# Exponential on the score banks and a minimum behind it, and another TensorE order, in a small decoder layer

### What is the reference?

```
x = layernorm(x + attn(x))              # linear attention: states = k^T v per head, product of two, q @ state,
                                        # layer norm with gain and bias, @ Wo + bo
x = layernorm(x + xattn(x, ctx, mask))  # 16 heads of 16, 375 context rows:
    scores = clip(q k^T / 4, -100, 100);  scores = where(mask == 0, -inf, scores)
    out = softmax(scores) @ v @ wo + bo
x = layernorm(x + ffn(x))               # 8 experts, the best 2, and a shared expert
```

### What was edited?

The score banks are read by the exponential, into `ex`; VectorE then takes the minimum of `ex` with a bound that is exp(80) where the mask is set and 0 where it isn't, into `pr`. The middle units do this in one instruction of 896 columns instead of two of 448. Score banks are released by the exponential. TensorE's `xb1` work is split and moves to bank 5, behind the states; values, transposes and scores are put in another order.

```diff
-CLIP = 400.0
-MASKED = -4e30
+CLIP = 100.0
+LARGEST = math.exp(CLIP + SHIFT)
@@ scalar
-            key_out(0)
-
             act.wait_ge(l_o1, 16)
             for t in range(CT):
                 nc.scalar.activation(wo1g[:, t, :], wo1[:, t, :], ACT.Copy, ...
+            key_out(0)
             act.wait_ge(a_qTmm, 1)
             nc.scalar.copy(qT[:, :, :], tiled(bank[2][:, 0:CT * S], CT)).then_inc(a_qT, 1)
-            act.wait_ge(a_xb_mm, 1)
-            nc.scalar.copy(xb1[:, :], bank[6][0:S, 0:C]).then_inc(a_xb, 1)
             act.wait_ge(a_outT, 1)
             nc.scalar.copy(oT1[:, :, :], tiled(bank[1][:, 0:CT * S], CT)).then_inc(a_oT1, 1)
+            act.wait_ge(a_xb_mm, 1)
+            nc.scalar.copy(xb1[:, :], bank[5][0:S, 0:C]).then_inc(a_xb, 1)
             key_out(1)
...
             def exponential(u, halves):
-                act.wait_ge(b_clip, 2 * u + halves.stop)
-                nc.scalar.activation(pr[u][:, halves], uc[u][:, halves], ACT.Exp, bias=shift_col[0:KP, :],
-                                     scale=0.25).then_inc(b_exp, 1)
+                act.wait_ge(b_score, u + 1)
+                first_bank = score_at[u % 2]
+                nc.scalar.activation(ex[u][:, halves].rearrange("p n h s -> p n (h s)"),
+                                     banks[0:KP, first_bank + halves.start:first_bank + halves.stop, 0:W], ACT.Exp,
+                                     bias=shift_col[0:KP, :], scale=0.25).then_inc(b_exp, 1)
...
+            attended(1)
             attended_turned(0)
-            attended(1)
             attended_turned(1)
@@ vector
-            nc.vector.tensor_scalar(masked[:, :, :], mask[:, :, :], 0.0, MASKED, ALU.is_equal,
-                                    ALU.mult).then_inc(c_masked, 1)
+            nc.vector.tensor_scalar(bound[:, :, :], mask[:, :, :], 0.0, LARGEST, ALU.not_equal,
+                                    ALU.mult).then_inc(c_bound, 1)
...
-            dve.wait_ge(c_masked, 1)
-            nc.vector.tensor_scalar(bound[:, :, :], masked[:, :, :], CLIP, None, ALU.add).then_inc(c_bound, 1)
...
-            def clip(u, half):
+            def clip(u, halves):
                 kt = u % KT
-                dve.wait_ge(b_score, u + 1)
+                n = halves.stop - halves.start
+                dve.wait_ge(b_exp, parts_to(u, halves.stop - 1))
...
-                nc.vector.scalar_tensor_tensor(
-                    out=uc[u][:, half], in0=tiled(bank[score_at[u % 2] + half][0:KP, 0:W], HG), scalar=-CLIP,
-                    in1=bound[:, kt, :].unsqueeze(1).broadcast_to([KP, HG, S]), op0=ALU.max, op1=ALU.min).then_inc(
-                        b_clip, 1)
+                limit = bound[:, kt, :].unsqueeze(1).broadcast_to([KP, n * HG, S])
+                nc.vector.tensor_tensor(pr[u][:, halves].rearrange("p n h s -> p (n h) s"),
+                                        ex[u][:, halves].rearrange("p n h s -> p (n h) s"), limit,
+                                        ALU.min).then_inc(b_clip, 1)
...
             queries_out(0)
+            queries_out(1)
             for u in range(UNITS):
-                clip(u, 0)
-                clip(u, 1)
-                if u == 0:
-                    queries_out(1)
+                if halved(u):
+                    clip(u, slice(0, 1))
+                    clip(u, slice(1, 2))
+                else:
+                    clip(u, slice(0, 2))
@@ tensor
             add_bias(gated_bank[2][0:S, 0:C], R1_Q, C)
+            pe.wait_ge(c_x_bo, 1)
+            add_tokens(bank[5][0:S, 0:C], x_bo, start=True)
             pe.wait_ge(l_q, 16)
...
             keys(0, 0)
             keys(0, 1).then_inc(k_mm[0], 1)
-            pe.wait_ge(a_y, 2)
-            pe.wait_ge(c_x_bo, 1)
-            add_tokens(bank[6][0:S, 0:C], x_bo, start=True)
-            pe.wait_ge(l_small, 16)
-            pe.wait_ge(l_o1, 16)
-            product(bank[6][0:S, 0:C], lambda t: sm[:, S_LNB + t:S_LNB + t + 1].broadcast_to([P, S]),
-                    lambda t: wo1[:, t, :], start=False).then_inc(a_xb_mm, 1)
...
             last.then_inc(a_outT, 1)
+            pe.wait_ge(l_small, 16)
+            pe.wait_ge(l_o1, 16)
+            product(bank[5][0:S, 0:C], lambda t: sm[:, S_LNB + t:S_LNB + t + 1].broadcast_to([P, S]),
+                    lambda t: wo1[:, t, :], start=False).then_inc(a_xb_mm, 1)
             pe.wait_ge(c_o1c, 1)
...
+            pe.wait_ge(a_xb, 1)
             values(0, 0)
...
                 if u >= 2:
-                    pe.wait_ge(b_clip, 2 * (u - 1))
+                    pe.wait_ge(b_exp, parts_to(u - 2, 1))
...
                 for half in range(2):
-                    pe.wait_ge(b_exp, exps_to(u, half))
+                    pe.wait_ge(b_clip, parts_to(u, half))
...
             score(0)
             score(1)
-            for u in range(2, UNITS):
-                score(u)
-                weigh(u - 2)
+            score(2)
+            score(3)
+            weigh(0)
+            score(4)
+            weigh(1)
+            weigh(2)
+            score(5)
+            weigh(3)
             rows_of(0)
             weigh(UNITS - 2)
...
             add_tokens(bank[1][0:S, 0:C], x1b, start=True)
+            weigh(UNITS - 1)
             columns_of(0)
-            weigh(UNITS - 1)
+            rows_of(1)
             second_output(0)
-            rows_of(1)
-            keep_warm(1, bank[6])
             columns_of(1)
             keep_warm(1, bank[6])
             second_output(1).then_inc(z2_mm, 1)
```

More of the change, by code:

```diff
@@ L1 @@
+import math
 from contextlib import ExitStack
@@ L139, in program @@
         va = sb("va", [KP, KT, H, 2 * D])
-        masked = sb("masked", [KP, KT, S])
         bound = sb("bound", [KP, KT, S])
         qz = sb("qz", [P, CT, HG, S])
-        uc = [sb(f"uc{n}", [KP, 2, HG, S]) for n in range(UNITS)]
+        ex = [sb(f"ex{n}", [KP, 2, HG, S]) for n in range(UNITS)]
         pr = [sb(f"pr{n}", [KP, 2, HG, S]) for n in range(UNITS)]
@@ L188, in program @@
         l_k, l_k2, l_up, l_rows = sems("l_k", 2), sem("l_k2"), sems("l_up", 2), sem("l_rows")
-        c_ones, c_va, c_pad, c_o1g, c_wmean, c_o1c, c_identb, c_masked, c_bound = (
+        c_ones, c_va, c_pad, c_o1g, c_wmean, c_o1c, c_identb, c_bound = (
             sem("c_ones"), sem("c_va"), sem("c_pad"), sem("c_o1g"), sem("c_wmean"),
-            sem("c_o1c"), sem("c_identb"), sem("c_masked"), sem("c_bound"))
+            sem("c_o1c"), sem("c_identb"), sem("c_bound"))
         c_zeros, c_bh, c_bl, c_x_bk, c_wid, c_x_bo, c_x1b = (
@@ L208, in program @@
         x1T_mm, x1T_ready, q_mm, q_out = sem("x1T_mm"), sem("x1T_ready"), sem("q_mm"), sem("q_out")
-        b_score, b_clip, b_exp, b_pv = sem("b_score"), sem("b_clip"), sem("b_exp"), sem("b_pv")
+        b_score, b_exp, b_clip, b_pv = sem("b_score"), sem("b_exp"), sem("b_clip"), sem("b_pv")
         b_oT, b_otr, b_rec, b_ob, b_obTmm, b_obT, z2_mm = (
@@ L230, in halved, with parts_to @@
             return u in (0, UNITS - 1)
-        def exps_to(u, half):
+        def parts_to(u, half):
             whole = sum(2 if halved(v) else 1 for v in range(u))
@@ L835, in score @@
                 if u == 0:
-                    pe.wait_ge(a_xb, 1)
                     pe.wait_ge(c_o1c, 1)
@@ L880, in columns_of @@
                 if t == 0:
-                    pe.wait_ge(b_clip, 2 * (UNITS - 1))
+                    pe.wait_ge(b_exp, parts_to(UNITS - 2, 1))
                 pe.wait_ge(b_ob, t + 1)
```

### What does the profiler show before the change?

How to read it: one execution, slowest core, us unless ns; L and a number is a source line. 1 busy time by engine, 2 the same in 40 slices (tenths; PEclk the granted TensorE clock), 3 DMA queues, 4 the chain that set the end, 5 groups by cost and what they waited for, 6 DMA issues and landing times.

```text
span 57.5 us, 994 instructions; the slowest of 8 cores (55.8 to 57.5 us)
## 1 busy us (share of the span) xinstructions
PE 46.6 (81%) x364; PEld 30.7 (53%) x364; DVE 29.1 (51%) x86; ACT 24.6 (43%) x54; POOL 15.2 (27%) x32
## 2 busy tenths in 40 slices
PE   3966990999999699999798996995959999999000
PEld 1315850875796577495142443751329689996000
DVE  0011065089807937303799888303554996544530
ACT  0090554264454204240277869542024959673000
POOL 6936043273000093830000000000060495000300
PEclk9999999999999999999999999999999999999999
DMA  0788989999999402799999989998200000000002
GB/s 0 181 237 167 291 272 282 328 301 309 285 257 186 73 18 20 93 148 103 139 111 180 172 148 165 168 128 168 54 0 0 0 6 0 0 11 0 0 0 80
DMA packets 4747, 7.30 MB, mean 127 GB/s; under 512 B 311, under 2 KB 3108, under 8 KB 4614
## 3 DMA queue, kind: packets, MB, share of 16 engines
q0 software_dynamic: 2336, 2.88, 36.6%
q1 hardware_dynamic: 2402, 4.34, 25.8%
q10 hardware_dynamic: 4, 0.01, 0.2%
HBM read 10.01 MB, written 0.11 MB: 176 GB/s over the span
## 4 chain that ended last, share of the span: by engine, by line
PE 43%; DMA 14%; issue 13%; DVE 12%; POOL 5%; ACT 5%; SPq 2%; POOLq 1%; DVEq 0%
DMA wq<-in_w_q 14%; PE bank L687 8%; PE bank L849 5%; DVE uc L590 5%; POOL xs L324 5%; PE bank L750 5%; PE bank L811 5%; PE bank L740 3%; PE bank L865 3%; PE bank L695 3%; PE bank L888 2%; ACT pr L395 2%; PE bank L775 2%; PE bank L756 2%; PE bank L701 1%
## 5 line engine op out<-in xcount | busy, mean ns | idle before, releaser
L294 POOL TENSOR_TENSOR rstds<-var_eps,neg_half 112x1 f32<-112x1 f32 x4 | 2.3, 566 | 30.2 <-DVE var_eps L551 30.2
L395 ACT ACTIVATE pr<-uc,shift_col 125x448 f32<-125x448 f32 (+1 forms) x8 | 6.6, 852 | 4.6 <-DVE uc L590 4.5
L590 DVE SCALAR_TENSOR_TENSOR uc<-bank,bound 125x448 f32<-125x448 f32 x12 | 6.8, 616 | 2.0 <-PE bank L849 1.9
L849 PE MATMUL bank<-qz,kT 64*125 64x448 f32 x24 | 5.9, 576 | 0.7 <-DVE uc L590 0.7
L707 PE MATMUL bank<-zeros 128*128 128x512 bf16 x13 | 4.9, 495 | 0.9 <-POOL zeros L264 0.9
L454 ACT ACTIVATE hr<-bank 128x336 bf16<-128x336 f32 x8 | 3.4, 453 | 1.0 <-PE bank L687 0.9
L865 PEld LDWEIGHTS bank<-pr,va 125*32 125x32 f32 x96 | 2.1, 109 | 3.0 <-issue 2.3
L865 PE MATMUL bank<-pr,va 125*32 125x112 f32 x96 | 3.5, 265 | 0.0
L324 POOL TENSOR_SCALAR xs<-x,ssel 112x256 bf16<-112x256 f32 x3 | 2.9, 959 | 2.5 <-DVE ssel L645 2.5
L849 PEld LDWEIGHTS bank<-qz,kT 64*125 64x125 f32 x24 | 2.0, 182 | 2.7 <-issue 1.4
L687 PE MATMUL bank<-xsT,wu 128*128 128x112 bf16 x48 | 3.3, 212 | 0.0
(11 more groups left out here) (140 smaller groups left out, 94.9 us busy)
## 6 DMA issues: line engine op xcount, KB each, us to landing
wu<-in_w_up POOLq DMA_DIRECT2D x1, 1056.0 KB, 12.6
wd<-in_w_down POOLq DMA_DIRECT2D x1, 1024.0 KB, 16.7
wk<-in_w_k SPq DMA_DIRECT2D x3, 256.0 KB, 5.4
wq<-in_w_q SPq DMA_DIRECT2D x2, 256.0 KB, 8.6
wv<-in_w_v SPq DMA_DIRECT2D x1, 512.0 KB, 8.5
wo<-in_w_o SPq DMA_DIRECT2D x2, 256.0 KB, 10.3
sd<-in_sh_down SPq DMA_DIRECT2D x1, 384.0 KB, 13.1
wdl<-in_w_down_last POOLq DMA_DIRECT2D x1, 384.0 KB, 18.7
```

Of the source, the lines that this page charges most:

```text
L395: nc.scalar.activation(pr[u][:, halves], uc[u][:, halves], ACT.Exp, bias=shift_col[0:KP, :], scale=0.25).then_inc(b_exp, 1)
L590: nc.vector.scalar_tensor_tensor(out=uc[u][:, half], in0=tiled(bank[score_at[u % 2] + half][0:KP, 0:W], HG), scalar=-CLIP, in1=bound[:, kt ...
L849: last = nc.tensor.matmul(bank[score_at[u % 2] + half][0:KP, 0:W], kT[rows, t, kt * KP:(kt + 1) * KP], qz[rows, t, :, :], start=True, stop ...
```

### How long did it take before?

| | before |
|---|---|
| median of 3 runs | 59.27 us (59.23 to 61.35) |
| profiled execution, its own time | 59.35 us |
| its span, slowest core | 57.5 us |
| spans of the 8 cores | 55.8 to 57.5 us |
| PE / PEld busy | 46.6 us (81%) / 30.7 us (53%) |
| DVE / ACT / POOL busy | 29.1 (51%) / 24.6 (43%) / 15.2 us (27%) |
| granted TensorE clock, slowest core | 1.000 |

### What happened to the run time?

Change in run time: -3.1%.

| | before | after |
|---|---|---|
| median of 4 runs | 59.38 us (59.23 to 61.35) | 58.19 us (57.4 to 59.15) |
| ratio, 95% interval | | 0.969, 0.963 to 0.975 |
| profiled execution, its own time | 59.35 us | 57.4 us |
| span of the slowest core | 57.5 us | 55.5 us |
| PE / DVE / ACT busy | 46.6 / 29.1 / 24.6 us | 46.4 / 28.4 / 24.4 us |

What follows compares the result with a forecast made beforehand. TensorE was taken to end last in both stretches and to bound the score loop; about 1.0 us plus 0.3 to 0.4 us, 1.4 us off 59.27, gave 57.9 us, range 57.0 to 58.8.

Steps and rivals of the forecast that it cites:

- two stretches: Attention before the cross-attention, net about 1.0 us, and the score loop with its tail, net about 0.3 to 0.4 us.
- States 1.3 us earlier: Before the cross-attention: without the bias work directly ahead of them on TensorE, state products start about 1.3 us earlier.
- The bias product put back behind the transposed output costs 0.35 us: Ahead of the `wo1c` product: the 0.86 us product partly fills TensorE's 0.53 us idle time; about 0.35 us is paid.
- The token adds cost nothing, because TensorE waits for the query weights: Ahead of the query-weight product: the 0.44 us of token adds go into TensorE's idle time and cost nothing.
- The score loop keeps its pace and ends 0.3 us later: Score loop: TensorE bounds it before and after; three value units ahead of the last score make that end 0.3 us later.
- The last value unit has less ahead of it: Behind the score loop: only the bias adds stay ahead of it; it starts near 37.0 us instead of 37.32.
- The rest moves forward whole: Expert part, behind attention: unchanged, it moves forward whole with the 1.4 us gained.

### Why was the prediction right, and where its steps were not?

The forecast was 57.9 us, faster: 1.4 us off the 59.27, in two stretches, about 1.0 us ahead of the cross-attention and 0.3 to 0.4 in it. The ratio of 0.969 (0.963 to 0.975) is 1.8 us off the 59.27. The main cause of the gain is the one named first: TensorE no longer does 1.30 us of bias work between the first key product and the products that make the attention states. That is worth 1.2 us of the 2.0 us by which the span of the slowest core fell; the other 0.8 us lie in the cross-attention, where the forecast had half of it. Both stretches were forecast too small, so no overestimate made up for a miss.

- **States 1.3 us earlier: right.** In the kernel before, the row of the state products is `16.40 0.89 PE bank L775 x8`, behind the bias work. From the first product with `w_v` to the states took 4.90 us before and 3.64 after. With only this work moved in the kernel before, the stretch from the first product with `w_v` to the first score took 14.15 instead of 15.22 us, while its attention stage stayed at 14.27 us; with it put back in the changed kernel, the stretch was 15.2 us again. The two times of the first of these don't separate (ratio 0.990, interval 0.974 to 1.006); the stage lengths of eight cores carry the claim.
- **The bias product put back behind the transposed output costs 0.35 us: too much.** It and the following product with `wo1c` took 1.73 us in a row, where TensorE's wait for ScalarE's copy and the lone product took 0.51 + 1.09; so 0.13 us were paid. The forecast set the new product against the wait and missed that matmuls in a row overlap: the second one cost 0.87 instead of 1.09 us.
- **The token adds cost nothing, because TensorE waits for the query weights: wrong on most cores.** It waited 1.31 us on the core that the forecast read; on the other seven cores of that execution it had no idle time directly ahead of the query-weight product. After, the slowest core had its first weights late (6.65 us) and no wait from there on; the adds were 0.62 us of its chain. Over eight cores the query-weight product started at 9.2 us in the median with the adds ahead of it, 9.0 before, and 8.7 with them put back, each from one execution in which the cores lie 1.1 to 1.7 us apart. The latest core had 9.9 in all three, and in both kernels compared it is the slowest. What the adds cost the whole time doesn't show beside this scatter.
- **The score loop keeps its pace and ends 0.3 us later: wrong.** Its last score ended 7.93 us behind the first one's start, before 8.00. The forecast took the banks as free at the same moment. But VectorE had put the second masked query (0.59 us) between the clips of unit 0 and 1, and the fourth score waited for it; with the exponential on the banks that lies elsewhere. The fourth score started 3.58 instead of 4.00 us behind the first. The chain of the kernel before:

```profile
28.76 0.59 DVE qz L582
29.36 1.07 DVE uc L590 x2
...
30.56 1.02 PE bank L849 x4
```

The new order did delay the last score, but by 0.17 us and not 0.3: with scores and value units alternating again it ended 7.76 us behind the first one's start.

- **The last value unit has less ahead of it: right.** It started 2.0 us behind the last score's end, before 2.7, and the forecast had 2.1. That is most of the 0.8 us of this stretch. That it takes both parts of the change was not foreseen: with the clip put back ahead of the exponential attention took 14.14 us, with the old order behind the loop 14.18 us, with both new 13.46, before 14.27.
- **The rest moves forward whole: right,** 12.30 us before and after.

The exponential on the banks isn't worth anything in itself here. With the clip first again and two operations moved, the masked query ahead of the clips and the copy of the first sums ahead of one exponential, attention took 13.28 us, less than in the changed kernel. So what the swap of engines bought is that those two waits went; how the gain divides between them no run shows. The paired scores bought nothing: with scores and value units alternating in the changed kernel, it was 13.28 us too.

One consequence was in no step. In the kernel before, and in the changed kernel with the bias work alone put back, a 16 KB packet of an instruction queue, taken to be TensorE's, began at 27.6 to 35.0 us on 14 of 16 cores. On the four where it began latest, at 33.4 us or later, TensorE paused 0.6 to 2.5 us inside a value unit and went on 1.3 to 1.4 us behind the packet's end. With the work moved the packet began at 18.8 to 20.5 us on 47 of 48 cores and none of them paused so. The changed kernel with that work alone put back took 61.46 us in the median (before: 60.30 beside it), though a core without a pause had only 1.1 us more than the changed kernel's slowest. The pauses are seen in the one profiled execution; that they make the other executions long is likely and not shown. The shorter attention stage leaves less room for a late packet: the product that pauses is due 9.3 us behind the first score, in the kernel before 10.0. The Trainium skill, in "Runtime: NRT & Kernel Launch", section "Instruction fetch mechanics", tells of a FIFO refilled in 16 KiB blocks by a DMA queue of its own, mostly hidden; the packet size of 16,384 bytes agrees, and if the packet is their cause, the four pauses show that it isn't always hidden here. Why the packet is late stays open: with the second load of expert weights issued 2 us later it still began at 27.3 to 32.9 us on six of eight cores. That the early packet also keeps some executions of the changed kernel shorter is argued, not shown.

### What carries over to other kernels?

Read an in-order engine's list for work that the next result doesn't need, and move it to where that engine waits on every core, not only on the core of the profile. When two engines swap their operations, look at what else stands between those operations on each of them: here a masked query and a copy held 0.8 us, and moving the two gave what the swap gave (13.28 us of attention, 13.46 with the swap). Where times scatter by more than the effect, compare the length of a stage on all cores.

### What did the hardware show that was not expected?

- With a late 16 KB instruction packet TensorE stops in the middle of a row of products: 1.4, 1.7 and 2.5 us on three cores of one execution, always at the same product, ending 1.3 to 1.4 us behind the packet's end. In the page of the profile it shows only as "issue". That the packet is the cause rests on this constant distance, on four cores; no experiment moved the packet alone.
- A pause of 2.9 us ahead of the first weight product, on one core, was followed by a granted clock of 0.65 from 8 to 12 us (0.50, which is 1.2 GHz, from 8 to 10), and that product took 2.05 us where it took 1.12 at 1.00. So on top of the pause 0.9 us went into that product. The Trainium skill, in "TensorE: Matmul & The Clock Gate", Part 1, describes a half-rate state after idling; the trace agrees, with the 0.50.
- The minimum of 448 float32 columns from SBUF took 0.62 us on VectorE, as long as the clip that read PSUM; ScalarE's exponential from two PSUM banks took 1.01 us for 896 columns, 1.04 from SBUF.
